# Attention run between the chains of the gated stage, the second normalization inside the last layer, the residual through DRAM and one ring for all weights

### What is the reference?

```python
xn = _layernorm(x)                       # x: (8, 2048, 1024)
x = x + attn(xn, ...) + ffn(xn, ...)

def attn(x, Wq, Wk, Wv, Wa, ba, Wo, gamma, beta):   # 8 heads of 64
    residual = x
    mu, var = mean(x), var(x)
    xn = (x - mu) / sqrt(var + 1e-5) * gamma + beta
    q, k, v = heads(xn @ Wq), heads(xn @ Wk), heads(xn @ Wv)
    alpha = sigmoid(heads(xn @ Wa + ba))
    k = k / maximum(norm(k), 1e-12)
    def step(S, inp):
        q_t, k_t, v_t, a_t = inp
        S = a_t[..., None] * S + k_t[..., None] * v_t[..., None, :]
        return S, einsum('bhji,bhj->bhi', S, q_t)
    _, outs = scan(step, S0, (q, k, v, alpha))
    return outs @ Wo + residual

def ffn(x, ...):                          # 1024 -> 4096 -> 4096 -> 4096 -> 1024
    h = silu(tlin(x, w1_w, w1_s)) * tlin(x, w2_w, w2_s)
    h = gelu(tlin(h, h1_w, h1_s))
    h = gelu(tlin(h, h2_w, h2_s))
    return tlin(h, w3_w, w3_s)            # tlin(x, w, s) = (x @ w.T) * s
```

### Which lines change?

Per half there are now three stretches. In the first, generators for the gated stage and for attention are run in turn: after each chain of eight matmuls of the gated stage come two steps of attention, until attention is through. The second holds h1 and h2, the third w3, into which the first half weaves the second half's normalization, one step per 16 matmuls. The barriers between stages are waits on the tokens of the buffers. Attention adds Wo's product, x (loaded in tiles of 128x512 f32) and xn, and stores the sum in a DRAM tensor; the last layer loads it from there. All feed-forward weights pass through one ring of five buffers of 512 KB (bf16), filled in order by POOL. In attention the state has 64 columns, masks and decays are applied to several chunks at once, and the statistics of four normalization tiles share their small ACT operations. Only the last matmul of a chain counts up a semaphore, and an engine no longer waits for its own instruction before unless the data ask for it. The weights lie in other orders in DRAM, and all the scale vectors come in one load.

```diff
...
     def emit(self, eng, fn, inc=None, by=1):
-        if eng in SELF_SEM and eng != "tensor":
-            self.wait(eng, self.tok(SELF_SEM[eng]))
...
+    def mm(self, out, lhsT, rhs, st, sp, inc=False, **kw):
+        def fn(e):
+            return e.matmul(out, lhsT, rhs, start=st, stop=sp, **kw)
+        if inc:
+            return self.emit("tensor", fn)
+        self.quiet("tensor", fn)
+        return None
+
...
+class Ring:
...
+    def load(self):
+        n = self.issued
+        if n >= len(self.sources):
+            return
+        i = n % len(self.bufs)
+        b = self.b
+        b.wait("gpsimd", self.free.get(n - len(self.bufs)))
+        self.landed[n] = b.dma("gpsimd", f"wr{i}", self.bufs[i][:, :], self.sources[n])
+        self.issued += 1
+
+    def next(self):
+        n = self.used
+        self.used += 1
+        return n, self.bufs[n % len(self.bufs)], self.landed[n]
+
+    def done(self, n, *toks):
+        self.free[n] = list(toks)
+        self.load()
+
+
...
-                        _ln_phase(b, nc, h, t0h, x_d, stats, mvcol, cc,
-                                  ident_f, ident_b, gam, bet,
-                                  xn, xn2, acc, lctx, issue_acc_ld,
-                                  getattr(b, "h2_done", None) if h else None)
-                        b.barrier()
...
-                        _u_stage(b, nc, h, w1_d, w2_d, s1c, s2c, xn, h_sb, wub,
-                                 getattr(b, "h2_done", None) if h else None)
-                        b.barrier()
...
-                    _attn_phase(b, nc, h, wq_d, wk_d, wv_d, wa_d, wo_d, ban, cc,
-                                e2, e2b, zeros64, mask2, ident_b, xn2, acc,
-                                S_sb, S_bf, tap)
-                    b.barrier()
...
-                prev_store_toks = _ffn_tail(b, nc, h, h1_d, h2_d, w3_d,
...
+def build_program():
...
+        wring = [tail(f"wring{i}", [128, 2048], BF16) for i in range(5)]
...
+        for h in range(2):
+            sources += [u_d[oc] for oc in range(NHC)]
+            sources += [h1_d[oc, k] for oc in range(NHC) for k in range(2)]
+            sources += [h2_d[oc, k] for oc in range(NHC) for k in range(2)]
+            sources += [w3_d[oc, k] for oc in range(NDC) for k in range(2)]
+        ring = Ring(b, wring, sources)
...
+        def ln_phase(h, xn, xn2, temp_at, banks, start_toks):
...
+                sv = None
+                for i in range(4):
+                    st = stats[i]
+                    xi = xin[i]
+                    b.wait("vector", lands[i])
+                    b.emit("vector", lambda e, st=st, xi=xi: e.bn_stats(st[:, 0:6], xi[:, 0:512]))
+                    bt = b.emit("vector", lambda e, st=st, xi=xi: e.bn_stats(st[:, 6:12], xi[:, 512:1024]))
+                    b.wait("vector", bt)
+                    sv = b.emit("vector", lambda e, st=st, i=i: e.bn_aggr(mva[:, 2 * i:2 * i + 2], st[:, 0:12]))
+                    if i == 1:
+                        yield
+                b.wait("scalar", sv, gp_tok)
+                a = b.act(l1, mean_var[:, :, 1], AF.Ln, bias=cc[:, 0:1])
+                b.wait("scalar", a)
+                b.act(r1, l1, AF.Exp, scale=-0.5)
+                a = b.act(w1, l1, AF.Exp, scale=-1.0)
+                b.wait("vector", a)
+                v = b.tt(vw, w1, mean_var[:, :, 1], ALU.mult)
+                b.wait("scalar", v)
+                a = b.act(l2, vw, AF.Ln, bias=cc[:, 0:1])
+                b.wait("scalar", a)
+                a = b.act(r2, l2, AF.Exp, scale=-0.5)
+                yield
+                b.wait("vector", a, xnt_free)
+                ntok = None
+                for i in range(4):
+                    v = b.ts(xnt[i][:, :], xin[i][:, :], mva[:, 2 * i:2 * i + 1],
+                             r1[:, i:i + 1], ALU.subtract, ALU.mult)
+                    b.wait("vector", v)
+                    ntok = b.ts(l2t[i][:, :], xnt[i][:, :], r2[:, i:i + 1], None, ALU.mult)
+                    xin_free[i] = v
+                    if i == 1:
+                        yield
+                yield
+                for kind, tiles in ((0, xnt), (1, l2t)):
+                    for k in range(4):
+                        bank = banks[nbank[0] % len(banks)]
+                        nbank[0] += 1
+                        pb = ps[bank][:, :].bitcast(BF16)
+                        b.wait("tensor", ntok, ident_tok, pfree.get(bank))
+                        pt = None
+                        for c in range(2):
...
+                            for i in range(4):
+                                pt = b.tr(pb[:, c * 512 + i * 128:c * 512 + (i + 1) * 128],
+                                          tiles[i][:, dc * 128:(dc + 1) * 128], ident[:, :],
+                                          inc=(c == 1 and i == 3))
+                        if kind == 0:
+                            dst = xn[:, :].rearrange("q (c t) -> q c t", t=TH)[
+                                :, 2 * k:2 * k + 2, g * 512:(g + 1) * 512]
+                            src = pb.rearrange("q (c t) -> q c t", t=512)
+                            b.wait("scalar", pt, start_toks)
+                            pfree[bank] = b.acopy(dst, src)
+                        else:
...
+        def u_phase(h, xn, dst, start_toks):
+
+            silu_free = [None, None]
+            b.wait("tensor", start_toks)
+            b.wait("vector", start_toks)
+            for j in range(NHC // 2):
+                for m in range(2):
+                    oc = j + 16 * m
+                    n, wt, landed = ring.next()
+                    b.wait("tensor", landed)
+                    for ti in range(2):
+                        for w in range(2):
+                            bank = 2 * ti + w
+                            b.wait("tensor", pfree.get(bank))
+                            mt = None
+                            for ic in range(NDC):
+                                mt = b.mm(ps[bank][:, :],
+                                          wt[:, w * 1024 + ic * 128:w * 1024 + (ic + 1) * 128],
+                                          xn[:, ic * TH + ti * 512:ic * TH + (ti + 1) * 512],
+                                          ic == 0, ic == NDC - 1, inc=(ic == NDC - 1))
+                            if w == 0:
+                                b.wait("scalar", mt, silu_free[ti])
+                                pfree[bank] = at_ = b.act(silu[ti][:, :], ps[bank][:, :], AF.Silu,
+                                                          scale=s1c[:, oc:oc + 1])
+                            else:
+                                b.wait("vector", mt, at_)
+                                pfree[bank] = silu_free[ti] = dst.done[m, ti, j] = b.stt(
+                                    dst.t[m][ti][:, j * 512:(j + 1) * 512], ps[bank][:, :],
+                                    s2c[:, oc:oc + 1], silu[ti][:, :], ALU.mult, ALU.mult)
+                                if ti == 1:
+                                    ring.done(n, mt)
+                            yield
+
+        def attention(h, xn, xn2, arena, start_toks):
...
+            b.wait("tensor", wv_t)
+            for t in range(NCH):
+                bank = bk[t % 4]
+                b.wait("tensor", pfree.get(bank))
+                mt = None
+                for ic in range(NDC):
+                    mt = b.mm(ps[bank][:, :], xn2[:, ic * TH + t * 128:ic * TH + (t + 1) * 128],
+                              wv[:, ic * DI:(ic + 1) * DI], ic == 0, ic == NDC - 1,
+                              inc=(ic == NDC - 1))
+                b.wait("scalar", mt)
+                pfree[bank] = b.acopy(v_tm[:, t * DI:(t + 1) * DI], ps[bank][:, :])
+                yield
+
...
+            def pair(p):
...
+                proj(Bp["w0"], 0, X)
+                yield
+                mt = proj(Bp["w0"], 1, Y)
+                b.wait("gpsimd", mt)
+                wq_t = load_w(par, "w0", wq_d[p])
+                tsc = Bp["tsc"]
+                b.wait("scalar", mt, pair_end.get(p - 2))
+                pfree[X] = b.act(tsc[:, 0:512], ps[X][:, :], AF.Exp, bias=ban[:, p:p + 1], scale=-1.0)
+                pfree[Y] = b.act(tsc[:, 512:1024], ps[Y][:, :], AF.Exp, bias=ban[:, p:p + 1], scale=-1.0)
+                b.wait("scalar", pfree[Y])
+                sp = b.act(tsc[:, :], tsc[:, :], AF.Ln, bias=1.0)
+                yield
...
+                b.wait("tensor", k2t, pfree[X])
+                b.mm(ps[X][0:2, :], e2[:, :], Bp["k2"][:, 0:512], True, True)
+                b.wait("tensor", pfree[Y])
+                mt = b.mm(ps[Y][0:2, :], e2[:, :], Bp["k2"][:, 512:1024], True, True, inc=True)
+                b.wait("scalar", sc)
+                b.act(ktm[p][:, :], tsc[:, :], AF.Exp, scale=-1.0)
+                ends = tsc[:, :].rearrange("q (n c) -> q n c", c=CHUNK)[:, :, CHUNK - 1]
+                ce = b.act(cend[p][:, :], ends, AF.Exp, scale=-1.0)
+                b.wait("vector", ce)
...
+                    b.wait("tensor", rt, pfree[bank])
```

(266 more changed lines are left out.)

923 lines of the change are left out of this document (232 added, 691 removed).

### What does the profiler show before the change?

One profiled execution on the slowest core, in us unless ns is written; L12 is line 12 of the kernel. 1 busy time (PEld: TensorE's weight loads), 2 busy tenths in 40 slices (PEclk: granted clock), 3 DMA queues, 4 the chain that ended last, 5 costly groups with the idle time before them and its releaser, 6 DMA issues.

```text
span 3093.2 us, 32687 instructions; the slowest of 8 cores (3081.7 to 3093.2 us)
## 1 busy us (share of the span) xinstructions
PE 2712.9 (88%) x13024; PEld 1247.6 (40%) x13024; DVE 396.8 (13%) x809; ACT 448.9 (15%) x776; POOL 170.2 (6%) x339
## 2 busy tenths in 40 slices
PE   1599756899999999999927996559999999999998
PEld 1244223344444444444413443224444444444443
DVE  3322245000000000000143223440000000000000
ACT  2211332000010000010022113311000100000100
POOL 0011000000000000000001110000000000000000
PEclk9999866999999999999968997669999999999999
DMA  5244210444443544444433541124444444444443
GB/s 110 45 78 76 48 28 15 83 80 76 75 82 55 96 72 79 79 72 84 97 119 62 79 78 28 28 40 84 71 79 79 72 82 70 81 75 75 82 82 82
DMA packets 72085, 222.39 MB, mean 72 GB/s; under 512 B 25856, under 2 KB 25856, under 8 KB 53504
## 3 DMA queue, kind: packets, MB, share of 16 engines
q0 software_dynamic: 44928, 195.06, 36.4%
q1 hardware_dynamic: 27008, 25.25, 2.8%
HBM read 406.93 MB, written 8.39 MB: 134 GB/s over the span
## 4 chain that ended last, share of the span: by engine, by line
PE 85%; DVE 6%; DMA 3%; issue 2%; ACT 2%; SPq 0%; DVEq 0%; ACTq 0%; POOL 0%; POOLq 0%
PE ph_h L829 64%; PE pu_h L443 14%; PE pa_h L536 3%; PE pa_h L790 1%; DMA acc_h<-xf 1%; DVE xn_h L394 1%; DMA hw_h<-h1t 1%; DVE acc_h L401 1%; DVE pm_q_h L684 1%; DVE pm_q_h L682 1%; DVE cinvp_s_h L642 1%; DMA w_s_h<-wa 1%; DVE Sbf L759 0%; DMA xin_h<-x 0%; DVE Sbf L755 0%
## 5 line engine op out<-in xcount | busy, mean ns | idle before, releaser
L829 PE MATMUL ph_h<-hbuf_h,hw_h 128*128 128x512 bf16 x5120 | 1109.6, 380 | 25.8 <-DMA hw_h<-h1t 23.7
L829 PE MATMUL ph_h<-g_h,hw_h 128*128 128x512 bf16 x4096 | 884.4, 379 | 2.2 <-ACT g_h L837 2.2
L829 PEld LDWEIGHTS ph_h<-hbuf_h,hw_h 128*128 128x128 bf16 x5120 | 501.6, 98 | 633.8 <-issue 32.9
L829 PEld LDWEIGHTS ph_h<-g_h,hw_h 128*128 128x128 bf16 x4096 | 400.6, 98 | 485.9 <-issue 3.1
L443 PE MATMUL pu_h<-xn_h,wub_h 128*128 128x512 bf16 x2048 | 446.5, 381 | 36.4 <-DMA wub_h<-w2t 36.4
L443 PEld LDWEIGHTS pu_h<-xn_h,wub_h 128*128 128x128 bf16 x2048 | 201.2, 98 | 281.2 <-issue 42.4
L843 DVE SCALAR_TENSOR_TENSOR acc_h<-ph_h,s3c,acc_h 128x512 f32<-128x512 f32 x32 | 24.0, 751 | 1997.8 <-PE ph_h L829 1997.8
L837 ACT ACTIVATE hbuf_h<-ph_h,hs2c 128x512 bf16<-128x512 f32 x128 | 88.0, 688 | 798.5 <-PE ph_h L829 798.5
L837 ACT ACTIVATE g_h<-ph_h,hs1c 128x512 bf16<-128x512 f32 x128 | 88.0, 687 | 781.2 <-PE ph_h L829 781.2
L459 DVE SCALAR_TENSOR_TENSOR hbuf_h<-pu_h,s2c,silu_h 128x512 bf16<-128x512 f32 x128 | 96.1, 751 | 372.0 <-ACT silu_h L454 365.3
L363 PE MATMUL pT_xn_h<-ident_b,xn_tile_h 128*128 128x128 bf16 x128 | 16.2, 307 | 145.1 <-DVE ln_tile_h L347 108.9
(11 more groups left out here) (90 smaller groups left out, 769.7 us busy)
## 6 DMA issues: line engine op xcount, KB each, us to landing
hw_h<-h1t POOLq DMA_DIRECT2D x64, 1024.0 KB, 8.2
hw_h<-h2t POOLq DMA_DIRECT2D x64, 1024.0 KB, 8.2
wub_h<-w1t POOLq DMA_DIRECT2D x64, 256.0 KB, 3.9
wub_h<-w2t POOLq DMA_DIRECT2D x64, 256.0 KB, 4.7
hw_h<-w3t POOLq DMA_DIRECT2D x16, 1024.0 KB, 9.1
xin_h<-x SPq DMA_DIRECT2D x16, 512.0 KB, 5.3
acc_h<-xf SPq DMA_DIRECT2D x16, 512.0 KB, 7.8
out<-acc_h SPq DMA_DIRECT2D x16, 512.0 KB, 8.8
```

The costliest lines, as they stand in the source:

```text
L829: e.matmul(bank[:, :], lhs, rhs, start=st, stop=sp))
```

### What were the times without the change?

| what | value |
|---|---|
| time, median of 3 runs | 3155.53 us (3093.66, 3155.53, 3446.33) |
| profiled execution: span of the slowest core | 3093.2 us |
| spans of the 8 cores | 3081.7 to 3093.2 us |
| PE busy | 2712.9 us (88%), 13024 matmuls |
| ACT busy | 448.9 us (15%) |
| DVE busy | 396.8 us (13%) |
| POOL busy | 170.2 us (6%) |
| chain that ended last | PE 85%, DVE 6%, DMA 3%, issue 2%, ACT 2% |

### What did the forecast say?

PE was taken to bound the kernel: 2620 us of work plus 90 first normalization, 10 ends, 70 attention's steps, 100 residual and 20 lost clock gave 2910 us; predicted 2900 us, range 2790 to 3010.

### Did it help?

The edit saved 4.1% of the run time.

The changed kernel takes 2966.82 and 2970.46 us, the kernel before 3093.66 and 3094.14 us: a ratio of 0.9594, 95% interval 0.9574 to 0.9615, so 4.1% faster.

| stretch | before, us | after, us | change |
|---|---|---|---|
| to the gated stage's first matmul (first normalization) | 120.5 | 58.5 | -62.0 |
| gated stage and attention, first half | 438.2 | 440.3 | +2.1 |
| h1, h2, w3 of the first half and the second normalization | 1090.2 | 1033.3 | -56.9 |
| gated stage and attention, second half | 436.1 | 438.8 | +2.7 |
| h1, h2, w3 of the second half, to the end | 1008.2 | 998.1 | -10.1 |

The account below looks back on a forecast made before the run.

Parts of the forecast that it names:

- The residual's loop: Wo's steps in attention: each x load issued behind the previous store, about 5 us a step, 32 steps give 100 us.
- PE's own time: Whole kernel: PE needs 2620 us, from 2440 us of large-layer and gated-stage matmuls and 180 us for attention's.
- lost clock: Residual's steps in attention: matmuls lose 20 us there to a lower granted clock.
- The idle time: PE's waits: 90 us first normalization, 10 us first load and last store, 70 us attention's steps, 100 us residual.
- the first normalization's term: Kernel start: the first normalization still stands alone, about 90 us of idle time.
- the ends': Kernel start and end: the first load and the last store leave 10 us.
- The steps of attention: Attention: PE waits on chains through ACT and DVE; 70 us allowed for pairs, chunks and Wv's load.
- The normalizations: The first stands alone with about 90 us idle; the second goes under the last layer, with no time counted.
- The ring as the way to the other side: Weight ring, strongest rival: 352 loads one at a time, 8.2 us each, add about 450 us, ending at 3360 us; slower by over 2%: 0.03.

### Why was the prediction right, and where its terms were off?

The kernel became 4.1% faster (2967 against 3094 us) because its normalizations and the starts of its layers cost less. The slowest core's span fell by 124 us: PE's waits in the normalizations fell from 145 to 72 us, its waits for the first weights of the gated stage and of h1 from 60 us to none, its own work by 10 us, other starts and the end by 9 us, while its waits in attention grew by 28 us. The kernel did not become 8% faster because the residual's new loop in attention costs 118 us. (In this loop, 16 steps a half, SP issues the load of a tile of x, PE multiplies by Wo, DVE adds the two and xn, and SP issues the store of the sum.)

Shown by runs: with the weight ring kept from loading ahead at the starts of stages, the kernel took 3016 us and not 2967 (some 10 us of it are a longer wait for Wv, whose load then stood behind the ring's); with the second normalization run outside the last layer the span is 19 us longer; and the kernel before, with the residual's load and adds left out of its normalizations, took 31 us less, PE's waits there falling by 24 us. Of the 73 us that the normalizations won, the last two cover some 43. The rest was not isolated; four tiles sharing their small ACT operations are the likely source, and engines that no longer wait for their own instruction before may have a part. The interleaving of attention with the gated stage gave 12 us in all: run behind the gated stage, attention makes the span that much longer (40 us longer where the residual's loads come early). The two stages together last 440 us a half against 438 before, 12 us of these the wait for h1's first weights.

**The residual's loop: right in mechanism, a little small.** The prediction said that SP issues the load of each tile of x only behind the store of the tile before, and that DVE, held by the load, holds the gated stage's products too, for 100 us of waits. PE waited 77.7 us for the residual's sums and 36.1 us for those products, 114 us. A step took 7.0 us where 5 were estimated, mostly since a 256 KB load took 4.5 us in the median, from 2.9 to 8.7 us, and not the estimated 3.3. The run that settles it: with the tiles loaded three steps ahead and nothing else changed, the kernel took 2848 us, and Wo's stretch of the first half 43 us in place of 105. The Trainium skill, DMA: Bandwidth & Descriptors, section "Anatomy of one DMA — SWDGE (gpsimd) path", says that a semaphore wait happens on the issuing sequencer before dispatch, while the DMA engines just work through their queues. The trace agrees, for SP's queue too: in the 105 us of the first half's loop SP waited 84.5 us for DVE's adds, 14 times, with the DMA engines busy for 0.44 of it.

**PE's own time: the term that was mis-sized.** The prediction saw two things to win, PE's idle time and the time that matmuls lost at a low granted clock in attention. For the second it expected a clock near full in the interleaved stretch and gave 2620 us of PE work and 20 us of lost clock, 2640 us against 2713 before. This gain did not come: PE was busy for 2702.9 us, 63 us more than the 2640. In the stretch of the gated stage and attention it was busy for 346.0 and 343.3 us a half, and for 345.7 and 343.4 before. The gated stage's 2048 matmuls took 490 us against 446 before, as they now run among attention's waits (mean clock 0.91 in the pairs and chunks, 0.69 in Wo's steps), and the other matmuls 217 us where 180 were estimated. Interleaving moves lost clock from attention's matmuls to the gated stage's: with the early loads, the gated stage's took 442 us where attention ran behind it and 479 us where it was interleaved, and all matmuls but those of the gated stage and the large layers 253 and 207 us. Interleaved and with the early loads, the stretch of the pairs and chunks still has a mean clock of 0.89, so the many waits of the pairs, each a few us, are the likely rest.

**The idle time: right in sum, in part by luck.** The idle terms add up to 270 us, and PE was idle for 266, so PE's own time is all that the sum of 2910 us missed. (The forecast was rounded down to 2900.) But the first normalization's term was 44 us too long and the ends' 5 us, and the terms of the second normalization, the residual's loop and attention's steps were 25, 14 and 6 us too short; that these cancel was not foreseen.

**The steps of attention: right.** 70 us were allowed for Wv's load, pairs and chunks; PE waited 20.9 us for Wv, 17.1 and 14.0 us for k's products and norms, 17.0 us for Wa and 6.9 us for the state, 76 us.

**The normalizations: the first too long, the second not counted.** The first was put at 90 us of idle time and took 46 us (43.3 us for its tiles, 2.9 us for the constant of the bias), since the gated stage now starts at 58 us and not at 120. The second was put at nothing under the last layer and cost 25.4 us there: two groups of transposes stand in PE's order and wait for DVE's tiles, which are not ready when their step comes.

**The ring as the way to the other side: it did not come.** The prediction's strongest rival had each load of the ring take the 8.2 us of the old 1 MB loads, one at a time, and the kernel end at 3360 us. A 512 KB load landed in 5.2 us in the median (6.3 us for w3's), under the 6.9 us that its matmuls take, and PE never waited for the ring.

### What carries over to other kernels?

When one engine issues both the loads and the stores of a loop, a load stands behind the wait of the store before it: before a loop of load, add and store, write down the order on the issuing engine, and issue the loads a few tiles ahead of the stores. Here that was worth 118 us. When two stages are interleaved in the order of one engine, count the waits of the slower one at that engine's price: a wait stops both stages, and here the mean granted clock fell to 0.69 where the waits were longest. Weights that may load across a stage's end are worth measuring by themselves; here they took away 60 us of waits, where the interleaving brought 12 us.

### What did the runs show of the hardware?

With the tiles of x loaded three steps ahead, more of the residual loop's DMA is under way at once, and single transfers of 256 KB get slower: the DMA engines are busy for 0.81 of the loop's stretch (193 GB/s) where they were for 0.44 (90 GB/s), the load of x takes a median of 6.2 us to land against 4.5, and the store of the sum 6.6 us against 3.5, in the chain up to 10.3 us:

```profile
253.18 10.29 DMA res<-rs_h
...
265.12 7.91 DMA res<-rs_h
...
274.68 5.82 DMA res<-rs_h
```

The loads at the kernel's start are slowed by others too: with the weight ring held back, PE began the transposes of the second group of tiles at 43.6 us, and at 49.8 us with the ring loading beside x.
